# A fused perceiver kernel: order of the lag mixer and the gates, and a router that picks its experts on logits and scales them on GpSimd

## The chip, the cores and the metric

One Trainium2 chip, one core. The metric is the device time of one execution in microseconds; a kernel's time is the median of its runs. TensorE multiplies matrices into the eight PSUM banks, VectorE and ScalarE read them out, GpSimd works on SBUF only, SyncE's queue issues the DMAs.

## What is computed

Input: x of 8 x 64 tokens with 512 features, and a context of 8 x 256 x 128. Each of two layers adds a cross attention, a mixer and an MLP to x, each on the normalised x. The change lies wholly in the last two stages, cut here to what matters:

```
# L1 mixer: along the batch axis (8 steps), a causal filter per feature
k[d, l] = sum_n p*beta*gamma/4 * (1-p)^l ;  p = sigmoid(delta)*sigmoid(alpha)
x = x + silu(conv(norm(x), k))                 # 8 lags
# L1 MLP with LoRA experts
probs = softmax(xf @ Wr.T);  topw, topi = top_k(probs, 2)     # 8 experts
for e: h = silu(gate_base + xf@Ag.T@Bg.T*2) * (up_base + xf@Au.T@Bu.T*2)
       acc += (h @ Ad.T @ Bd.T * 2) * weight_e
x = x + silu(gate_base)*up_base @ Wd.T + acc
```

All arithmetic is fp32 to the eye of the reference: a matmul operand is split into a "high" part (rounded by a ScalarE copy into the fp32r type) and a "low" part (a VectorE or GpSimd subtraction), and each product is made of three matmuls (`three`, L467).

## The kernel before

The program is written out by hand: each engine has one block of code whose instructions it runs in order, and semaphores tie the blocks together. TensorE's block starts at L459, ScalarE's at L1075, VectorE's at L1402, GpSimd's at L1931, SyncE's queue at L399. The eight PSUM banks have a plan (`psum_plan`, L55): each result `x` has a bank and a turn; `begin(x)` on TensorE waits until the former user of the bank has freed it, `full(x)` and `emptied(x)` are what the readers and their followers wait for. `mixer_order` (L131) and `mlp_order` (L137) name the banks of the last two stages. X holds the 512 tokens as 4 tiles of 128; XT holds their transposes, high and low part.

*Mixer.* A normalised tile is transposed (`tokens2`, L871; results "T4"), split by ScalarE (`high_tile`) and VectorE (`low_tile`). For each of 4 feature chunks `c` and each lag `l`, `lag_products` (L875) multiplies by a diagonal matrix, in two halves `h` of 256 tokens: half 0 needs lags 0 to 3 (`near`) and half 1 all eight (`far` are 4 to 7). The results "YH" go through a silu on ScalarE (`mixed_silu`, L1323) into YM, back through a transpose (`mixed`, L892, results "TY"), and VectorE adds them to X and takes the statistics (`mixed_added`, L1803). After each pair of tiles comes the next normalisation: `scales(5, ...)`, `normalise` (L1460, L1462), the transposes `tokens3` (L897, results "T5") and their split. Between these, VectorE makes the low parts of the first two MLP weight chunks (`chunk_low`, L1815 and L1817) and of the router and expert input weights (agu, L1831).

*Router and expert inputs.* `router_logits(h)` (L930) multiplies the tokens of a half by Wr into "lt", ScalarE copies it out, four small transposes (L1035) make "lg" with tokens on the partitions, ScalarE copies that to `rt` in SBUF and VectorE starts: maximum, subtraction, exponent on ScalarE, sum, reciprocal and product (the softmax), then twice `largest` (L1852), which finds the largest probability and, by ranks, the first expert that has it. From these come four mask tiles of 128 x 512, all signalled by one semaphore (`masks_ready`): mask 0, the first expert's lanes; mask 1, second minus first, which turns the first expert's input into the second's; masks 2 and 3, the same experts with their weights. Meanwhile `expert_inputs` (L939) makes "ug" and "uu" (x times Ag and Au of all experts), which ScalarE copies into `mk[0]` and `mk[1]`. `mask_transposed(k)` (L949) turns a mask round; `um_masked` (L1899) multiplies it into an expert's input, and `um_highs` in ScalarE's order (L1386) and `um_low` (L1894) split it. The two input tiles of the first expert and the two of the second share two buffers, so the second pair waits for the first one's split.

*MLP loop.* For each of 11 chunks `f` of 128 hidden features: `base` (L955) makes gate and up (halves `early` and `late` of the tokens for f = 0 and 1), `expert(f, 1)` (L970) adds the first expert's input on the same banks, `expert(f, 2)` the difference to the second, and `expert_down` (L985) takes the results down into "z". Between these steps the same two banks are read: `gate` (L1369) is the silu on ScalarE, `gated` (L1874) the product on VectorE, `gated_high` (L1378) and `gated_low` (L1884) split it. The order of these gates is

```python
order = [(0, 0)]                              # L125, (chunk, 0 base / 1, 2 expert)
for f in range(NF):
    order += [(f, 1)] + ([(f + 1, 0)] if f + 1 < NF else []) + [(f, 2)]
```

`expert` waits, for f = 0, until the split inputs are there; and its `begin` waits for `gated` of the step before on the same banks. GpSimd makes the low part of chunks 2 to 10 (`low_rest`, L1938, L1941), and masks 2 and 3, once turned round, are copied by ScalarE to `mk[2]` and `mk[3]` right after gate 1, for use with z at the very end.

## Time and profile before

| what | value |
|---|---|
| runs | 576.42, 576.42, 576.87 us, median 576.42 |
| profiled execution | 575.97 us |
| its span, first to last instruction | 573.8 us |
| TensorE busy | 538.2 us, 94% of the span |
| VectorE, ScalarE, GpSimd busy | 363.5, 272.9, 150.3 us |
| mean granted TensorE clock | 0.999 |

The span is what the trace covers; the rest of the profiled execution's time lies around it. A timeline row gives start, duration, engine, line of the kernel, operation, output and inputs, and in brackets how long the engine stood idle before it and what released it. Matmuls overlap each other: a 512-column one shows 0.39 us, though one starts every 0.23 us.

### The profile page before, as it was taken

What the parts mean: (1) busy time and instruction counts of PE and PEld (TensorE: products, weight loads), DVE (VectorE), ACT (ScalarE), POOL (GpSimd) and SP (SyncE); (2) the same over time, 40 slices, a digit from 0 to 9 for tenths busy, and PEclk for the clock granted to TensorE, in tenths of its full rate; (3) what the DMA queues carried; (4) which work ended last, traced back from release to release, by engine and by line L of the source; (5) the groups of instructions that cost most, each with busy time, mean ns of one, the idle gap of its engine ahead of it and who ended that gap; (6) DMA issues with size and microseconds to landing.
All of it is one profiled execution on the core that took longest, in us unless ns stands there. A gap on an engine that the chain in (4) does not pass through costs nothing.

```text
span 573.8 us, 7762 instructions
## 1 busy us (share of the span) xinstructions
PE 538.2 (94%) x2910; PEld 430.9 (75%) x2910; DVE 363.5 (63%) x739; ACT 272.9 (48%) x508; POOL 150.3 (26%) x173
## 2 busy tenths in 40 slices
PE   5999999999899999999999989989797999999997
PEld 2665766867688877799799778779685777777775
DVE  4588489969879985565465479789557343454400
ACT  5875313358956245553553554443145454564200
POOL 5240200400846032121111135100020332596000
PEclk9999999999999999999999999999999999999999
DMA  8430223160070302401220020301004331110000
GB/s 346 193 147 1 107 114 146 51 243 1 0 284 2 116 41 73 175 1 58 100 93 1 1 93 0 140 2 50 1 1 192 124 138 69 50 51 1 2 37 37
DMA packets 7380, 47.08 MB, mean 82 GB/s; under 512 B 816, under 2 KB 1072, under 8 KB 4272
## 3 DMA queue, kind: packets, MB, share of 16 engines
q1 hardware_dynamic: 7344, 46.59, 21.4%
q8 instruction: 23, 0.38, 0.3%
q14 instruction: 13, 0.11, 0.1%
HBM read 45.54 MB, written 1.05 MB: 81 GB/s over the span
## 4 chain that ended last, share of the span: by engine, by line
PE 61%; DVE 25%; ACT 7%; issue 4%; DMA 1%; SPq 1%; POOL 0%; DVEq 0%; ACTq 0%
PE bank L469 12%; PE bank L471 11%; PE bank L470 11%; PE bank L558 3%; DVE STG L1882 2%; PE bank L683 2%; PE bank L808 2%; PE bank L1012 2%; PE bank L1013 2%; PE bank L1011 2%; PE bank L771 2%; DVE CONST L1568 2%; PE bank L732 2%; PE bank L480 1%; DMA STG<-in_wq 1%
## 5 line engine op out<-in xcount | busy, mean ns | idle before, releaser
L2002 POOL TENSOR_SCALAR PW<-PW,CONST 128x256 f32<-128x256 f32 x64 | 30.0, 482 | 119.5 <-DVE CONST L1785 109.5
L1941 POOL TENSOR_TENSOR RING<-STG,RING 128x512 fp32r<-128x512 f32 (+1 forms) x27 | 31.7, 1202 | 104.0 <-ACT RING L1342 62.1
L469 PE MATMUL bank<-XT,RING 128*128 128x512 f32 (+1 forms) x104 | 38.3, 369 | 5.0 <-DVE XT L1409 2.7
L1409 DVE TENSOR_TENSOR PTW<-bank,PTW 128x512 fp32r<-128x512 f32 x32 | 22.1, 690 | 32.8 <-ACT PTW L1080 32.8
L1882 DVE TENSOR_TENSOR STG<-STG,bank 128x512 f32<-128x512 f32 x33 | 22.5, 683 | 31.8 <-ACT STG L1376 31.7
L1308 ACT ACTIVATE PW<-bank,CONST 128x256 f32<-128x256 f32 x32 | 15.2, 475 | 51.5 <-DVE CONST L1772 51.4
L1970 POOL TENSOR_SCALAR STG<-STG,CONST 128x512 f32<-128x512 f32 x24 | 19.6, 840 | 73.5 <-DVE CONST L1576 73.5
L470 PE MATMUL bank<-XT,RING 128*128 128x512 f32 (+1 forms) x104 | 37.1, 357 | 0.0
L471 PE MATMUL bank<-XT,RING 128*128 128x512 f32 (+1 forms) x104 | 37.1, 357 | 0.0
L683 PE MATMUL bank<-FCT,XT 128*128 128x512 f32 x128 | 31.5, 397 | 0.7 <-ACT HB L1214 0.5
L711 PE MATMUL bank<-PJT,HT 128*128 128x512 f32 x128 | 30.4, 393 | 0.3 <-issue 0.3
L469 PE MATMUL bank<-WO,CC 128*128 128x512 f32 x64 | 26.4, 413 | 4.0 <-DVE CC L1409 2.4
L1889 DVE TENSOR_TENSOR HS<-STG,HS 128x512 fp32r<-128x512 f32 x22 | 18.7, 849 | 16.7 <-ACT HS L1381 16.7
L558 PE MATMUL bank<-STG 128*128 128x512 f32 x64 | 28.8, 593 | 0.0
L683 PEld LDWEIGHTS bank<-FCT,XT 128*128 128x128 f32 x128 | 23.4, 188 | 6.9 <-ACT HB L1214 0.9
L469 PEld LDWEIGHTS bank<-XT,RING 128*128 128x128 f32 x104 | 19.6, 189 | 11.6 <-DVE STG L1882 6.1
L711 PEld LDWEIGHTS bank<-PJT,HT 128*128 128x128 f32 x128 | 23.6, 188 | 5.8 <-ACT HB L1214 0.7
L1376 ACT ACTIVATE STG<-bank 128x512 f32<-128x512 f32 x33 | 19.6, 594 | 17.5 <-PE bank L471 14.7
L471 PE MATMUL bank<-WO,CC 128*128 128x512 f32 x64 | 25.1, 392 | 0.0
L470 PE MATMUL bank<-WO,CC 128*128 128x512 f32 x64 | 25.0, 391 | 0.0
L1381 ACT CAST HS<-STG 128x512 fp32r<-128x512 f32 x22 | 13.7, 621 | 21.9 <-DVE STG L1882 21.9
L1467 DVE TENSOR_TENSOR X<-X,bank 128x512 f32<-128x512 f32 x24 | 16.3, 678 | 11.4 <-PE bank L471 8.9
(309 smaller groups left out, 1590.5 us busy)
## 6 DMA issues: line engine op xcount, KB each, us to landing
STG<-in_queries SPq DMA_DIRECT2D x4, 2176.0 KB, 8.6
STG<-in_mlp SPq DMA_DIRECT2D x11, 704.0 KB, 4.1
STG<-in_values SPq DMA_DIRECT2D x4, 1280.0 KB, 6.1
STG<-in_fc SPq DMA_DIRECT2D x4, 1024.0 KB, 5.8
STG<-in_pj SPq DMA_DIRECT2D x4, 1024.0 KB, 4.8
STG<-in_fold_qk SPq DMA_DIRECT2D x1, 2048.0 KB, 11.9
STG<-in_fold_vo SPq DMA_DIRECT2D x1, 2048.0 KB, 7.5
WDF<-in_wd SPq DMA_DIRECT2D x2, 1024.0 KB, 6.8
```

What stands on the lines that cost most here:

```text
L469: pe.matmul(o, w[0], m[0], start=start, stop=False, skip_group_check=shared)
L470: pe.matmul(o, w[0], m[1], start=False, stop=False, skip_group_check=shared)
L471: return pe.matmul(o, w[1], m[0], start=False, stop=stop, skip_group_check=shared)
L558: last = pe.matmul(o[:, :], raw[:, 512 * k + P * n:512 * k + P * (n + 1)], raw[:, 2048 + 512 * k:2048 + 512 * (k + 1)], start=(k == 0), st ...
L683: last = pe.matmul(o[:, :], xt[:, s, k, P * t:P * (t + 1)], fct[:, k, 512 * n:512 * (n + 1)], start=(k == 0 and s == 0), stop=(k == KC - 1 ...
L711: last = pe.matmul(o[:, :], ht[:, t % 2, s, f, :], pjt[:, f, :], start=(f == 0 and s == 0), stop=(f == F0 // P - 1 and s == 1))
L1376: act.activation(sg[k % 2], psum(x)[:, :], ACT.Silu).then_inc(silu_made, 1)
L1409: dve.tensor_tensor(dst, psum(x)[:, :] if src is None else src, high.bitcast(F32), ALU.subtract).then_inc(*freed(x))
L1882: dve.tensor_tensor(hh[k % 2], sg[k % 2], bank[bank_of[x] + 1][:, :], ALU.mult).then_inc(*freed(x))
L1941: last = pool.tensor_tensor(dst[:, s], raw[:, s], high[:, s].bitcast(F32), ALU.subtract)
L1970: last = pool.tensor_scalar(stg4[:, i, s], stg4[:, i, s], wtot[:, at + 3:at + 4], MAGIC, ALU.mult, ALU.add)
L2002: last = pool.tensor_scalar(pw[:, b % 4, i, :], pw[:, b % 4, i, :], mxs[:, u + 4 + i:u + 5 + i], 1.0, ALU.mult, ALU.mult)
```

## The change

It has these parts.

- Mixer, TensorE: `mixed(0)` and `mixed(1)` go ahead of `lag_products(1, 1, far)`. The near lags of half 1 are no longer done chunk by chunk: lag 3 of all chunks first, then `tokens3(0)`, then lags 1 and 2 of all chunks, `tokens3(1)`, and lag 0 last.
- Mixer, ScalarE: the two silus of half 1 come behind the high parts of tokens 0 and 1. VectorE: `chunk_low(1)` moves behind the next normalisation, agu's low part behind the low parts of tokens 0 and 1.
- Router, TensorE: `router_logits(0)` goes ahead of `tokens3(2)`; `expert_inputs(0)` is done in two halves, one ahead of `router_logits(1)` and one behind; the banks of "T5" 2 and "lt" are given out accordingly.
- Router, VectorE: it reads the logits from PSUM, takes their maximum away and picks the first and second expert by equality with zero; there is no probability in that path. Mask 0 is signalled as soon as it is made, then mask 1. The exponent (ScalarE, into `rt[4]`) and its sum and reciprocal (`weight_sums`, VectorE, after gate 1) come later, and GpSimd makes the two weighted masks, straight into `mk[2]` and `mk[3]`, once it has the low part of chunk 2.
- TensorE transposes mask 0 ahead of the late base quarters, mask 1 after one of them, and masks 2 and 3 in the loop, in f = 1. `base(1, 1, late)` goes behind `expert(0, 1)`.
- Each expert's input tiles have buffers of their own (`mk[0]` and `mk[1]` become those of the second expert), and the waits between them are loosened. `gated(0)` stands between `um_low(0)` and `um_low(1)`, `gated(1)` ahead of `gated_low(0)`. ScalarE's copies of masks 2 and 3 move from gate 1 to gate 6. SyncE's DMA of `bd` waits for `um_split` 4.

```diff
@@ -136,7 +136,7 @@
 def mlp_order():
-    order = [(("T5", 2), 6), (("T5", 3), 7), (("lt",), 4), (("ug",), 6), (("lg",), 5), (("uu",), 7)]
+    order = [(("lt",), 4), (("T5", 2), 5), (("T5", 3), 7), (("ug",), 6), (("lg",), 5), (("uu",), 7)]
@@ -913,19 +914,21 @@
             lag_products(1, 0, far, True, False)
-            lag_products(1, 1, far, True, False)
             mixed(0)
             mixed(1)
+            lag_products(1, 1, far, True, False)
             lag_products(1, 2, far, True, False)
...
-            lag_products(1, 0, near, False, True)
-            lag_products(1, 1, near, False, True)
-            lag_products(1, 2, near, False, True)
+            for c in range(KC):
+                lag_products(1, c, near[3:], False, False)
             tokens3(0)
+            for c in range(KC):
+                lag_products(1, c, near[1:3], False, False)
             tokens3(1)
-            lag_products(1, 3, near, False, True)
+            for c in range(KC):
+                lag_products(1, c, near[:1], False, True)
...
             def mask_transposed(k):
+                if k < 2:
+                    pe.wait_ge(masks_ready, k + 1)
+                else:
+                    pe.wait_ge(weights_ready, k - 1)
                 o = begin(("tm", k))
...
-                    last = pe.transpose(o[:, P * t:P * (t + 1)], maskt[:, k, t, :], ident)
+                    src = maskt[:, k, t, :] if k < 2 else mk[:, k, P * t:P * (t + 1)]
+                    last = pe.transpose(o[:, P * t:P * (t + 1)], src, ident)
...
             pe.wait_ge(agu_split, 1)
+            router_logits(0)
             tokens3(2)
             tokens3(3)
-            router_logits(0)
+            expert_inputs(0, early)
...
             router_logits(1)
-            expert_inputs(0)
+            expert_inputs(0, late)
...
             expert_inputs(1)
+            mask_transposed(0)
             base(0, 0, late)
+            mask_transposed(1)
             base(0, 1, late)
             base(1, 0, late)
-            pe.wait_ge(masks_ready, 1)
-            mask_transposed(0)
-            mask_transposed(1)
-            base(1, 1, late)
-            mask_transposed(2)
-            mask_transposed(3)
             for f in range(NF):
                 expert(f, 1)
+                if f == 0:
+                    base(1, 1, late)
                 if 0 < f < NF - 1:
@@ -1056,6 +1064,9 @@
                     base(f + 1, 1)
+                if f == 1:
+                    mask_transposed(2)
+                    mask_transposed(3)
                 expert(f, 2)
@@ -1348,21 +1358,22 @@
...
-            mixed_silu(0)
+            mixed_silu(0, 0)
+            mixed_silu(0, 1)
             for t in (2, 3):
                 high_tile("T4", t, xt_high)
-            mixed_silu(1)
             for t in (0, 1):
                 high_tile("T5", t, xt_high)
+            mixed_silu(1, 0)
+            mixed_silu(1, 1)
             chunk_high(2)
...
+            act.activation(small[:, 33:34], minus_magic, ACT.Exp)
             copy_out(logits_t[0:E1, :], ("lt",), psum(("lt",))[0:E1, :])
-            act.activation(small[:, 33:34], minus_magic, ACT.Exp)
             copy_out(mk[:, 0, :], ("ug",))
-            copy_out(rt[:, 0, :, :], ("lg",), psum(("lg",))[:, 0:T * E1].rearrange("p (t e) -> p t e", t=T))
-            act.wait_ge(rt_ready, 1)
-            act.activation(rt[:, 0, :, :], rt[:, 0, :, :], ACT.Exp).then_inc(rt_exp, 1)
+            act.wait_ge(*emptied(("lg",)))
+            act.activation(rt[:, 4, :, :], rt[:, 0, :, :], ACT.Exp).then_inc(rt_exp, 1)
             act.activation(small[:, 34:35], minus_magic, ACT.Silu)
             copy_out(mk[:, 1, :], ("uu",))
...
+            def um_highs(k):
+                act.wait_ge(um_made, k + 1)
+                act.copy(um[:, k, 0, :], (sg[1], hh[1], mk[:, 0, :], mk[:, 1, :])[k]).then_inc(um_high, 1)
+            um_highs(0)
             gate(0)
...
+            um_highs(1)
+            gated_high(0)
+            um_highs(2)
+            um_highs(3)
             for k in range(1, len(gates)):
                 gated_high(k)
-                if k == 1:
+                if k == 6:
                     for i in (2, 3):
@@ -1822,15 +1837,15 @@
...
-            chunk_low(1)
             mixed_added(0)
             normalise(nx, 0, 2)
+            chunk_low(1)
+            for t in (0, 1):
+                low_tile("T5", t, xt_high, 5 * T + t + 1)
             dve.wait_ge(agu_high, 1)
             dve.tensor_tensor(agu[:, 1, :], STG[:, 6144:7200], agu[:, 0, :].bitcast(F32), ALU.subtract).then_inc(agu_split, 1)
-            for t in (0, 1):
-                low_tile("T5", t, xt_high, 5 * T + t + 1)
             mixed_added(2)
@@ -1839,44 +1854,47 @@
...
+            dve.wait_ge(*full(("lg",)))
+            link(dve.tensor_reduce(m4[0], logits, AX_X, ALU.max))
+            dve.tensor_tensor(below, logits, over(m4[0], E1), ALU.subtract).then_inc(*freed(("lg",)))
             dve.wait_ge(*emptied(("lg",)))
...
+            def first_of(src, onehot):
+                link(dve.scalar_tensor_tensor(out=onehot, in0=src, scalar=0.0, in1=ranks, op0=ALU.is_equal, op1=ALU.mult))
...
+            def lower_ranks(k, src):
+                dve.tensor_scalar(maskt[:, k, :, :].rearrange("p t (e r) -> p (t e) r", r=R),
+                                  over(src.rearrange("p t e -> p (t e)"), R), 2.0, None, ALU.mult).then_inc(masks_ready, 1)
+            first_of(below, first)
+            lower_ranks(0, first)
+            link(dve.scalar_tensor_tensor(out=rest, in0=first, scalar=-1e30, in1=below, op0=ALU.mult, op1=ALU.add))
+            link(dve.tensor_reduce(m4[3], rest, AX_X, ALU.max))
+            link(dve.tensor_tensor(rest, rest, over(m4[3], E1), ALU.subtract))
+            first_of(rest, second)
+            dve.tensor_tensor(step, second, first, ALU.subtract).then_inc(chosen, 1)
+            dve.wait_ge(chosen, 1)
+            lower_ranks(1, step)
+            def weight_sums():
+                dve.wait_ge(rt_exp, 1)
+                link(dve.tensor_reduce(m4[1], rt[:, 4, :, :], AX_X, ALU.add))
+                dve.reciprocal(m4[2], m4[1]).then_inc(weights_summed, 1)
...
-            um_tile = (sg[1], hh[1])
+            um_tile = (sg[1], hh[1], mk[:, 0, :], mk[:, 1, :])
...
-                dve.tensor_tensor(um[:, k, 1, :], um_tile[k % 2], um[:, k, 0, :].bitcast(F32), ALU.subtract).then_inc(um_split, 1)
+                dve.tensor_tensor(um[:, k, 1, :], um_tile[k], um[:, k, 0, :].bitcast(F32), ALU.subtract).then_inc(um_split, 1)
...
-                dve.tensor_tensor(um_tile[k % 2], mk[:, k % 2, :], psum(("tm", k // 2))[:, :], ALU.mult).then_inc(um_made, 1)
-            gated(0)
+                    dve.wait_ge(um_made, k - 1)
+                dve.tensor_tensor(um_tile[k], mk[:, k % 2, :], psum(("tm", k // 2))[:, :], ALU.mult).then_inc(um_made, 1)
             um_masked(0)
             um_low(0)
+            gated(0)
             um_low(1)
             um_masked(3)
-            gated_low(0)
             um_low(2)
             um_low(3)
-            for k in range(1, len(gates)):
+            gated(1)
+            gated_low(0)
+            gated_low(1)
+            weight_sums()
+            for k in range(2, len(gates)):
                 gated(k)
@@ -2010,9 +2031,22 @@
             pool.wait_ge(normed, 6 * T)
+            p_, first, second, m4 = rt[:, 4, :, :], rt[:, 2, :, :], rt[:, 3, :, :], small[:, 8:12]
+            def lower_weights(k, src):
+                link(pool.tensor_tensor(src, src, p_, ALU.mult))
+                pool.tensor_scalar(mk[:, k, :].rearrange("p (e r) -> p e r", r=R),
+                                   over(src.rearrange("p t e -> p (t e)"), R), 2.0, None, ALU.mult).then_inc(weights_ready, 1)
             for f in range(2, NF):
                 low_rest(ring[:, (f + 1) % 3, 1, :], STG[:, 2048 * (f % 2):2048 * (f % 2) + CH], ring[:, (f + 1) % 3, 0, :]).then_inc(ring_split, 1)
+                if f == 2:
+                    pool.wait_ge(weights_summed, 1)
+                    pool.wait_ge(chosen, 1)
+                    link(pool.tensor_tensor(p_, p_, over(m4, E1), ALU.mult))
+                    lower_weights(2, first)
+                    lower_weights(3, second)
                 if f >= 8:
...
```

In lines left out, the old router code (`largest`, the four masks, L1845 to L1872) goes, `mixed_silu` takes one bank at a time, `expert_inputs` takes a slice of the tokens, ScalarE's `gate(1)` waits for `um_split` 2 instead of 3 and VectorE's `gated(1)` for 2 instead of 4.

## Rows read from the trace of the kernel before

**Rows 1.** The page of the kernel before, its first line

```profile
span 573.8 us, 7762 instructions
```

**Rows 2.** Windows view: stretch, its us, then busy us of PE, PEld, DVE, ACT, POOL, clock

```profile
385.20:442.40 57.20, 49.33 (x371) 44.63 (x369) 39.35 (x104) 22.63 (x37) 3.51 (x3) 1.00 0.16 59
...
442.40:573.80 131.40, 125.47 (x533) 99.23 (x533) 49.02 (x66) 49.72 (x70) 44.61 (x35) 1.00 0.16 57
```

**Rows 3.** Timeline of TensorE, 392 to 462: start us, us, instruction, idle before

```profile
392.78 0.36 PE L886 MATMUL bank<-XT,LAGH 128*128 128x256 f32 x1
...
394.15 1.09 PE L480 MATMUL bank<-CONST,YM 128*128 128x128 f32 x8
...
402.11 1.03 PE L480 MATMUL bank<-CONST,NX 128*128 128x128 f32 x8
...
407.26 0.36 PE L469 MATMUL bank<-XT,RING 128*128 128x256 f32 x1 [2.69 <-DVE XT L1409]
...
415.62 1.06 PE L480 MATMUL bank<-CONST,NX 128*128 128x128 f32 x8 [1.50 <-issue]
...
418.33 0.28 PE L469 MATMUL bank<-XT,AGU 128*8 128x256 f32 x1 [0.27 <-DVE XT L1409]
...
422.61 0.41 PE L1035 MATMUL bank<-CONST,STG 8*128 8x8 f32 x4
...
437.46 0.51 PE L980 MATMUL bank<-UM,RING 128*128 128x512 f32 x1 [2.57 <-DVE STG L1882]
...
440.31 0.50 PE L980 MATMUL bank<-UM,RING 128*128 128x512 f32 x1 [0.45 <-DVE STG L1882]
...
442.36 0.49 PE L469 MATMUL bank<-XT,RING 128*128 128x512 f32 x1 [0.39 <-DVE STG L1882]
...
448.62 0.39 PE L980 MATMUL bank<-UM,RING 128*128 128x512 f32 x1
...
452.33 0.50 PE L469 MATMUL bank<-XT,RING 128*128 128x512 f32 x1
```

**Rows 4.** Timeline of VectorE, 393 to 451, same columns

```profile
393.12 1.62 DVE L1817 TENSOR_TENSOR RING<-STG,RING 128x1408 fp32r<-128x1408 f32 x1
...
394.84 0.69 DVE L1467 TENSOR_TENSOR X<-X,bank 128x512 f32<-128x512 f32 x1
...
400.40 1.00 DVE L1462 TENSOR_SCALAR NX<-X,CONST 128x512 f32<-128x512 f32 x2
...
416.90 1.29 DVE L1409 TENSOR_TENSOR XT<-bank,XT 128x512 fp32r<-128x512 f32 x2 [0.93 <-ACT XT L1080]
...
423.43 0.19 DVE L1845 TENSOR_REDUCE small<-CONST 128x4 f32<-128x32 f32 x1 [5.24 <-ACT CONST L1084]
...
423.64 0.19 DVE L1846 TENSOR_TENSOR CONST<-CONST,small 128x32 f32<-128x32 f32 x1
...
429.34 0.43 DVE L1868 TENSOR_SCALAR MASKT<-CONST 128x512 f32<-128x512 f32 x1
...
430.86 1.28 DVE L1904 TENSOR_TENSOR STG<-STG,bank 128x512 f32<-128x512 f32 x2 [0.49 <-PE bank L952]
...
439.57 0.69 DVE L1882 TENSOR_TENSOR STG<-STG,bank 128x512 f32<-128x512 f32 x1 [0.71 <-ACT STG L1376]
...
450.90 0.78 DVE L1889 TENSOR_TENSOR H0T<-STG,H0T 128x512 fp32r<-128x512 f32 x1 [0.76 <-ACT H0T L1381]
```

**Rows 5.** Timeline of ScalarE, 416 to 439, same columns

```profile
416.28 1.07 ACT L1080 CAST XT<-bank 128x512 fp32r<-128x512 f32 x2 [8.85 <-PE bank L480]
...
437.97 1.07 ACT L1084 COPY STG<-bank 128x512 f32<-128x512 f32 x2
```

**Rows 6.** Costliest groups of the page: GpSimd on 512 elements

```profile
L1970 POOL TENSOR_SCALAR STG<-STG,CONST 128x512 f32<-128x512 f32 x24 | 19.6, 840 | 73.5 <-DVE CONST L1576 73.5
```

**Rows 7.** Timeline of GpSimd, 39 to 42 us

```profile
39.95 1.34 POOL L1954 TENSOR_SCALAR CONST<-CONST 128x128 f32<-128x128 f32 x1 [6.00 <-ACT CONST L1164]
...
41.38 0.32 POOL L1955 TENSOR_TENSOR CONST<-CONST 128x64 f32<-128x64 f32 x1
```

More of the change, by code:

```diff
@@ L1381, in gated_high @@
                 act.copy(h0t[:, 0, f, :] if n == 0 else hs[n - 1][:, 0, :], hh[k % 2]).then_inc(hs_high, 1)
+            def um_highs(k):
+                act.wait_ge(um_made, k + 1)
+                act.copy(um[:, k, 0, :], (sg[1], hh[1], mk[:, 0, :], mk[:, 1, :])[k]).then_inc(um_high, 1)
+            um_highs(0)
             gate(0)
-            for k in range(4):
-                act.wait_ge(um_made, k + 1)
-                act.copy(um[:, k, 0, :], (sg[1], hh[1])[k % 2]).then_inc(um_high, 1)
-                if k == 1:
-                    gated_high(0)
+            um_highs(1)
+            gated_high(0)
+            um_highs(2)
+            um_highs(3)
             for k in range(1, len(gates)):
@@ L1839, in _ @@
                 low_tile("T5", t, xt_high, 5 * T + t + 1)
-            p_, tmp, first, second = rt[:, 0, :, :], rt[:, 1, :, :], rt[:, 2, :, :], rt[:, 3, :, :]
+            logits = psum(("lg",))[:, 0:T * E1].rearrange("p (t e) -> p t e", t=T)
+            below, first, second = rt[:, 0, :, :], rt[:, 2, :, :], rt[:, 3, :, :]
+            rest, step = rt[:, 1, :, :], rt[:, 5, :, :]
             m4 = [small[:, 4 * k:4 * k + 4] for k in range(6)]
+            ranks = expert_rank.unsqueeze(1).broadcast_to([P, T, E1])
@@ L1856, in largest @@
                 link(dve.tensor_reduce(m4[5], onehot, AX_X, ALU.max))
                 link(dve.tensor_tensor(onehot, onehot, over(m4[5], E1), ALU.is_equal))
-            largest(p_, m4[3], first)
-            link(dve.scalar_tensor_tensor(out=tmp, in0=first, scalar=-2.0, in1=p_, op0=ALU.mult, op1=ALU.add))
-            largest(tmp, m4[4], second)
-            link(dve.tensor_tensor(tmp, second, first, ALU.subtract))
-            masks = []
-            for k, src in enumerate((first, tmp, first, second)):
-                if k >= 2:
-                    link(dve.tensor_tensor(src, src, over(m4[3 + k - 2], E1), ALU.mult))
-                last = dve.tensor_scalar(maskt[:, k, :, :].rearrange("p t (e r) -> p (t e) r", r=R),
-                                         over(src.rearrange("p t e -> p (t e)"), R), 2.0, None, ALU.mult)
-                if k < 3:
-                    link(last)
@@ L1872, in _ @@
-            last.then_inc(masks_ready, 1)
+            def lower_ranks(k, src):
[5 more added lines that the diff above has]
+            link(dve.tensor_reduce(m4[3], rest, AX_X, ALU.max))
```

43 lines of the change are left out of this document (16 added, 27 removed).

## The prediction

> **What bounds the kernel now.** I read the page first [rows 1]: one span of 573.8 us; the profiled execution took 575.97, so 2.17 us lie around the span, and the median of the three runs is 576.42, 0.45 above it. Then the windows view [rows 2]. The change touches only what follows the last attention output, from 385.2 us on. From there to 442.4 (mixer, router, first expert step) TensorE is busy 49.33 of 57.20 us: 7.87 us of it are waits. The remaining 131.4 us (the steady MLP loop and the end) have 5.93 us of waits spread thinly. TensorE's granted clock is 1.00, the 2.4 GHz level, in both. So the order of TensorE's work sets the time, plus the places where it stands.
>
> The TensorE timeline names those places [rows 3]: 2.69 us at 407.26 (for the low halves of the transposed tokens 0 and 1), 1.50 at 415.62 (for normalised tokens 2), 0.27 at 418.33, 2.57 at 437.46 (second expert of f=0), 0.45 at 440.31 and 0.39 at 442.36. Nearly all of them are the ends of VectorE/ScalarE chains. In the steady loop 15 matmuls of 0.23 us from 448.62 end at 452.03 and the next starts at 452.33: a gap of 0.3 us per round.
>
> **The change, part by part.** I follow TensorE from wait to wait, with all times in the old trace's clock.
>
> *Mixer.* `mixed(0)`, `mixed(1)` go ahead of `lag_products(1, 1, far)`, which takes 1.37 us (392.78 to 394.15 holds one such group) [rows 3], so they start at 392.78; their ScalarE input is older than that. VectorE now adds them before `chunk_low(1)`, whose 1.62 us stood directly ahead of the add at 394.84 [rows 4]. A result of four transposes reaches the next engine 0.66 us after they start (415.62 to 416.28 [rows 3, 5]), so the add starts at 393.42, 1.42 earlier. The normalisation starts at 398.98 instead of 400.40 [rows 4]; its first tile is ready 0.5 later, and `tokens3(0)` goes at 399.6. TensorE gets there at 399.15 (a third of the near lags is ahead of it) and stands 0.45. `tokens3(0)` takes 0.48 with the change of weights, 24 lag matmuls at 0.12 take 2.9, so `tokens3(1)` goes at 402.97, 0.86 later than the pair's 402.11. But ScalarE no longer has the silus of the second half ahead of the two token casts: cast at 403.65, low half 0.62 after that (416.28 to 416.90 [rows 4, 5]), 0.69 long, so the low half is out at 404.96 and `base(0, 0, early)` starts at 405.2, against 407.26: **2.06 us gained**. `chunk_low(1)` (399.98 to 401.6) and the first token's low half fit before 404.27; the lag matmuls end at 404.9, the silus at 405.7, and `mixed(2)` wants them at 406.7. These three are costed at nothing under that cover; a slip of 1 us in the silus would begin to show.
>
> *Token round 2.* All up to `tokens3(2)` moves by 2.06: it goes at 413.56 instead of 415.62, being set by VectorE's chain from `mixed(2)`. The 12 matmuls of `router_logits(0)` (1.4 us) now fill the 1.5 us wait ahead of it, and half of `expert_inputs(0)` (1.45 us) takes their old place behind it. The wait for the low halves stays (418.33 becomes 416.27). Behind it 1.4 us of router and 1.45 us of the second half remain, where there were 1.4 and 2.79. So the transposed logits start at 419.2 instead of 422.61 [rows 3]: **3.4 us**, of which 1.34 are new.
>
> *Router.* Before, the logits passed through a ScalarE copy, the reduction began at 423.43, and all four masks were signalled together after 429.34 + 0.43. A small VectorE step costs 0.21 to 0.22 (423.43 to 423.64) [rows 4]. After: VectorE reads the bank at 419.8; two steps, three steps and one mask of 0.43 put mask 0 at 421.4; seven further steps, one hand-over and 0.45 put mask 1 at 423.35. TensorE ends `expert_inputs(1)` at 422.4, transposes mask 0, does a late base quarter to 424.35, transposes mask 1, and does two more quarters to 427.7. Neither mask is late: 1.0 us of slack on each. The exp table is loaded in an idle stretch of ScalarE, so the exponent and the silu table are done by 422.0, before the `uu` copy at 422.65.
>
> *First expert step.* The new critical chain starts at the end of `base(0, 1, late)`, 426.25: silu 426.45, VectorE `gated(0)` 427.08, `um_low(1)` to 428.4, `um_masked(2)` and `(3)` (1.28 for the two [rows 4]) to 429.65, `um_low(2)`, `(3)` to 431.1, then `gated(1)` 431.1 to 431.75. TensorE: `expert(0, 1)` at 427.85 to 429.35, `base(1, 1, late)` to 430.8, then it stands 1.0 us and starts `expert(0, 2)` at 431.84, against 437.46 [rows 3]: **5.6 us** in all. Its low halves and `expert_down(0, 1)` follow without a wait. Next `gated(2)`: before, ScalarE copied two mask banks ahead of its silu (437.97, 1.07 us [rows 5]); these copies go to the sixth gate, inside the loop, where ScalarE is busy 49.72 of 131.4 us [rows 2]. VectorE has two steps of `weight_sums` (0.4 us) ahead of it. It starts at 433.6, against 439.57 [rows 4]: 5.97. From here the chain is the old one, so `base(2, 0)` starts at 436.39 instead of 442.36: **5.97 us**.
>
> *Masks 2 and 3.* Their eight transposes (0.79 us, 0.87 with the change of weights) leave the stretch before the first expert, whose gain is in the times above, and come behind `base(2, 1)`, in the steady loop. There the 0.3 us gap hides part: **0.57 us lost**. Bounds: 0.87 (nothing hidden) and 0. They wait for GpSimd. It starts at 433.65 with three 128x32 products and two 512-wide scalings. The trace has none of 32 elements; one of 64 took 0.32 [rows 7] and a 512-wide one 0.84 [rows 6], together 2.9 with hand-overs, so the weights are there at 436.5, and TensorE asks at 448.62 - 5.97 = 442.65 [rows 3]. From above: the 128x128 one took 1.34 [rows 7]; at that cost per element a 512-wide scaling would take 5.4, and the five would end at 445.4, 2.7 us late. I take 0, since the 512-wide row is the nearest.
>
> Sum: 5.97 - 0.57 = 5.4 us off 575.97, or 570.6 for a profiled execution; as the median stood 0.45 above it, I forecast **571.0**.
>
> **A shared port.** `gated_low(2)` lies on the chain to `base(2, 0)` while GpSimd does its new work. Beside a GpSimd subtraction the same step took 0.78 [rows 4], against the 0.69 of a 512-wide step at 439.57: 0.09 us, which I count as nothing. The Trainium skill ("SBUF — State Buffer", Who interferes with whom) says that a VectorE instruction with two SBUF inputs and a GpSimd instruction that reads SBUF exclude each other for the whole instruction. By it the sum would be 4.6 us, since one 0.84 us scaling could stand in front. The rows so far bear out the small figure.
>
> **The rivals.**
> 1. *The new GpSimd work delays VectorE's chain.* `gated_low(2)` waits for a whole scaling of 0.84 us [rows 6]: gain 4.6, 571.8. For: the two instructions overlap in time by my schedule. Against: the 0.09 us above. The page's rule above is this case.
> 2. *The order in f=0 costs more.* `um_low(1)` stands behind `gated(0)`, and ScalarE's second high copy behind `gate(0)`. If handovers or reads of PSUM by the small steps cost 2 us more there than in my chain (some ten handovers), the gain is 3.4: 573.0.
> 3. *Slower.* TensorE reaches the transposes of masks 2 and 3 at 442.65, and all experts' and base work is queued behind them. If GpSimd finishes them later than 442.65 + 5.4 + 1.2 = 449.2, the kernel is slower than before (at 451, 578.2). From 433.65 that is over 15 us for five operations; even the dearest row gives 11.8 (2.7 late, 573.7). For: no row shows such shapes. Against: all rows.
> 4. *It is hidden.* The waits of the steady loop are paced by something other than TensorE, so that an earlier start is given back: 576.4. For it: TensorE still waits 5.93 us there. Against: a gap of 0.3 us per round of 9.97 us (442.36 to 452.33) [rows 3], and VectorE and ScalarE busy 38% of those 131.4 us each [rows 2].
>
> **How the numbers follow.** Forecast 0.69, rival 1 0.14, rival 2 0.10, rival 3 0.03, rival 4 0.04. The range runs from 569.6 (masks 2 and 3 wholly hidden, and the small steps each a little cheaper: 0.57 and 0.8) to 573.4, which takes in rivals 1 and 2. A measurement can tell about 0.2% (1.15 us) from no change. Faster by over that: the forecast, rivals 1 and 2, 0.93. Within: 0.04. Slower: 0.03.
>
> **What would show it.** TensorE's waits between 385.2 and `base(2, 0)` fall from 7.87 to about 2.5; `base(0, 0)` starts near 405.2, the transposed logits near 419.2, `expert(0, 2)` near 431.8, `base(2, 0)` near 436.4; no TensorE wait ahead of mask transposes 2 and 3; the round with them is 0.6 longer than its neighbours. The forecast is wrong if a wait over 1.5 us stands in the f=0 or f=1 steps, or ahead of those transposes.

## The result and the profile after

| | runs (us) | median |
|---|---|---|
| before | 576.42, 576.42, 576.87, 577.26 | 576.64 |
| changed kernel | 568.81, 568.81, 569.29, 571.33 | 569.05 |

The ratio is 0.9875 (95% interval 0.9853 to 0.9898): 7.6 us faster. The direction was right, the size was not: 571.0 was forecast, and the median lies below the stated range (569.6 to 573.4). The profiled execution of the changed kernel is the one of 571.33 us.

Two windows of its trace show where that one lost time. Columns: stretch, its us, busy us of PE, PEld, DVE, ACT and POOL (with instructions), TensorE's granted clock, DMA share, GB/s.

```profile
55.00:62.00 7.00, 5.07 (x15) 2.51 (x14) 4.01 (x6) 2.80 (x6) 2.66 (x9) 0.78 0.00 0
62.00:66.00 4.00, 4.00 (x32) 3.41 (x32) 0.16 (x1) 2.24 (x6) 0.85 (x3) 0.95 0.00 0
```

TensorE's clock fell there (0.50 from 59 to 62 us), long ahead of the changed part. So the changed kernel was run again (below): 569.12 to 569.72, median 569.27, and the profiled one of 569.72 has a clock of 1.00 throughout. Rows of "after" are from that trace. Its page begins:

```profile
span 567.7 us, 7788 instructions
PE 539.5 (95%) x2922; PEld 432.1 (76%) x2922; DVE 361.9 (64%) x732; ACT 273.1 (48%) x507; POOL 153.5 (27%) x178
```

The windows view, with the same columns:

```profile
384.90:442.10 57.20, 55.36 (x403) 49.85 (x402) 39.33 (x100) 24.73 (x37) 8.37 (x9) 1.00 0.18 62
442.10:567.70 125.60, 119.72 (x515) 94.91 (x512) 47.23 (x63) 47.74 (x68) 43.44 (x35) 1.00 0.17 58
```

In a stretch as long as that of [rows 2], TensorE waits 57.20 - 55.36 = 1.84 us instead of 7.87 (about 2.5 was forecast up to `base(2, 0)`). The steady part keeps its waits (5.88, before 5.93). GpSimd does 8.37 us in the first stretch instead of 3.51: the two weighted masks, and low parts that now fall inside.

The timeline of TensorE, with the steps of [rows 3]:

```profile
399.33 0.66 PE L481 MATMUL bank<-CONST,NX 128*128 128x128 f32 x4 [0.25 <-DVE NX L1477]
...
404.91 0.36 PE L470 MATMUL bank<-XT,RING 128*128 128x256 f32 x1 [0.17 <-issue]
...
413.22 1.11 PE L481 MATMUL bank<-CONST,NX 128*128 128x128 f32 x8
...
415.97 0.28 PE L470 MATMUL bank<-XT,AGU 128*8 128x256 f32 x1 [0.21 <-DVE XT L1424]
...
418.89 0.41 PE L1045 MATMUL bank<-CONST,STG 8*128 8x8 f32 x4
...
431.28 0.50 PE L989 MATMUL bank<-UM,RING 128*128 128x512 f32 x1 [0.76 <-DVE STG L1900]
...
435.67 0.50 PE L470 MATMUL bank<-XT,RING 128*128 128x512 f32 x1 [0.37 <-DVE STG L1900]
...
441.95 0.82 PE L961 MATMUL bank<-CONST,STG 128*128 128x128 f32 x6
```

The wait of 2.69 us at `base(0, 0, early)` is 0.17 now, that of 1.50 at `tokens3(2)` is gone, and that of 2.57 at `expert(0, 2)` is 0.76. The transposes of masks 2 and 3 start without a wait.

The whole trace moves by some us from execution to execution in code that no edit touches: over the 14 profiles of this study the first lag product starts between 384.41 and 388.00. The windows view shows most of the reason. Seven of the 14 have a fall of the clock to 0.50 for some 3 us somewhere ahead of it, such as the one above, and start it at 386.02 to 388.00; the seven without start it at 384.41 to 385.22. So I compare traces by the **section** from there to the start of the last two matmuls (one row of the timeline). It is 184.46 us before, 178.49 in the first trace of the changed kernel and 178.57 in the second: 5.9 us shorter. The medians differ by 7.6 (7.2 in the second set of runs). Two questions follow: are the parts worth what I said, and where do the other 1.3 to 1.7 us come from?

### The profile page after: what moved, and what is told of

It reads as the page before. It is cut to its first block, busy times and chain, and to the rows that moved or that the text cites. A ratio compares the mean times of both kernels' runs of the same rounds, so it can differ in the third digit from the quotient of the medians.

```text
span 569.4 us, 7788 instructions
## 1 busy us (share of the span) xinstructions
PE 540.6 (95%) x2922; PEld 432.5 (76%) x2922; DVE 361.5 (63%) x732; ACT 273.2 (48%) x507; POOL 153.5 (27%) x178
## 4 chain that ended last, share of the span: by engine, by line
PE 60%; DVE 27%; ACT 7%; issue 4%; DMA 1%; SPq 0%; POOL 0%; DVEq 0%; ACTq 0%
PE bank L470 12%; PE bank L472 10%; PE bank L471 10%; PE bank L559 3%; PE bank L684 2%; DVE STG L1900 2%; PE bank L809 2%; PE bank L1022 2%; PE bank L1021 2%; PE bank L1020 2%; PE bank L772 2%; PE bank L733 2%; DVE CONST L1583 2%; DMA STG<-in_wq 1%; PE bank L481 1%
## 5 line engine op out<-in xcount | busy, mean ns | idle before, releaser
L559 PE MATMUL bank<-STG 128*128 128x512 f32 x64 | 30.4, 620 | 0.0
L1091 ACT CAST XT<-bank 128x512 fp32r<-128x512 f32 x24 | 13.0, 595 | 31.4 <-PE bank L481 31.3
```

What stands on the lines that cost most here:

```text
L559: last = pe.matmul(o[:, :], raw[:, 512 * k + P * n:512 * k + P * (n + 1)], raw[:, 2048 + 512 * k:2048 + 512 * (k + 1)], start=(k == 0), st ...
```

## Experiments

Each is given with its section, and was run beside the kernel before, whose median stood at 576.5 to 576.7 each time. The first theory was the prediction's: a better order removes waits, and each is worth its length. Its rival came up with the spread of the runs: something in the kernel before costs time in most executions, but not in the profiled one.

### The changed kernel again, and its halves

`e1_after_again` has no edit.

> The changed kernel once more, unedited. Theory A (the gain above the forecast sits between the lag products and the MLP loop, where the steps were each a little cheaper than in my chain): the span before the lag products is as in the kernel before, 385.2 us within 0.3, and from their start to the end it is 182 us or less, against 188.6. Theory B (part of the gain, 1 to 1.6 us, lies ahead of the lag products, in code that the change does not edit): the lag products start at 384.2 or earlier and the rest takes 182.7, as in the first profile of the changed kernel. Time by both: 568.5 to 569.5.

Median 569.27 (569.12 to 569.72), ratio 0.9879 (0.9855 to 0.9902), section 178.57. The first lag product starts at 384.92, within 0.3 us of the 385.22 before, as theory A said; but the rest takes 182.8 us, not the 182 or less that A wanted. So the section gives 5.9 us, and not the whole 7.2 to 7.6. The 17 runs of the kernel before beside it run from 575.03 to 578.85: seven between 575.03 and 575.62, one at 576.37, nine from 576.48 up. Of the changed kernel's eight runs seven lie at 568.81 to 569.72, and the eighth (571.33) is the one with the early fall of the clock. **The kernel before has two groups; the changed one has one.** The granted clocks that go with the runs separate the groups. Over the 80 runs of the kernel before beside all experiments, the 25 up to 576.02 have 0.997 to 1.000, and 53 of the 55 from 576.09 up have 0.991 to 0.996.

`e2_mixer_only` is the kernel before with only the mixer's new order (TensorE's, ScalarE's, VectorE's):

```diff
+            mixed(0)
+            mixed(1)
             lag_products(1, 1, far, True, False)
-            mixed(0)
-            mixed(1)
...
+            for c in range(KC):
+                lag_products(1, c, near[3:], False, False)
             tokens3(0)
```

> The kernel before with the mixer's part alone (order of mixed, lags and tokens on TensorE, of silus and token casts on ScalarE, of chunk 1, agu and tokens on VectorE). By the forecast's first term 2.06 us less than before, 574.6, with base(0, 0) of the early tokens starting 22.0 to 20.0 us after the start of the lag products (22.04 before). Rival: the wait for normalised tokens 0 takes it back: over 575.5. If theory B is right and any edit moves the early part, the time is 573.5 or less.

Median 573.46 (573.21 to 573.80, six runs), ratio 0.995 (0.9931 to 0.9969). In the trace `base(0, 0, early)` starts 19.99 us after the first lag product, before 22.04: 2.05 us, as the sum had it (2.06), and the section is 1.95 shorter. The median fell by 3.02, and the spread is gone. So removing this wait is worth about 1 us more than its trace says. All six runs have a granted clock of 0.997; the profiled one shows the fall behind the second wait, of 2.57 us (0.50 from 436 to 439 us). The time is also the one that theory B of the expectation gave (573.5 or less), but `e4_spare_semaphores` and `e5_one_wait_filled` speak against B's reason, that any edit moves the early part.

`e3_all_but_mixer` is the reverse: the changed kernel with the mixer's old order on all three engines.

> The changed kernel with the mixer's part undone. By the forecast's terms 5.4 - 2.06 = 3.3 us less than before, 573.3. By what the changed kernel measured (7.6 in all), if the mixer's 2.06 is right: 571.1. If the two parts are not additive (the router's part needs tokens early), the sum of the gains of this kernel and of the mixer alone differs from 7.6 by over 1 us.

571.17, 571.26, 571.45, 572.75, 573.08 and 574.67, median 572.10, ratio 0.9924 (0.99 to 0.9947): the spread is back with the old mixer. The three low runs have a granted clock of 1.000, the others 0.997, 0.997 and 0.994. The parts add up: 4.38 us here and 3.02 in `e2_mixer_only` make 7.40, beside 7.2 to 7.6 for the whole. The profiled run is the highest, and its windows behind the 2.69 us wait read:

```profile
408.00:409.00 1.00, 0.55 (x2) 0.58 (x3) 0.20 (x1) 0.63 (x1) 0.00 (x0) 0.63 0.00 0
409.00:411.00 2.00, 2.00 (x12) 2.00 (x10) 0.00 (x0) 0.00 (x0) 0.00 (x0) 0.50 0.00 0
411.00:412.00 1.00, 1.00 (x8) 1.00 (x8) 0.00 (x0) 0.00 (x0) 0.00 (x0) 0.66 0.00 0
```

The clock is at its lower level, 1.2 GHz, for some 3 us from where TensorE resumes (at 408.45). The section of this trace is 182.01, 3.4 longer than the changed kernel's: the mixer's 2 and 1.4 for the fall.

`e4_spare_semaphores` asks whether the numbering of semaphores alone (the change adds some) moves the time:

```diff
+        spare = [sem("spare0"), sem("spare1")]
```

> The kernel before with two semaphores more that nobody uses, as the changed kernel has two more and so other semaphore numbers behind them. Theory A: 576.6, within 0.3 us. Theory B in the form that numbering or placing of the program moves the early part: differs from before by over 0.6 us.

Median 576.82, ratio 1.001 (0.9996 to 1.0023): nothing. Its profiled run (578.5) happens to be a high one of what is in effect the kernel before, so it shows what the first trace did not. Its TensorE timeline:

```profile
408.37 0.55 PE L470 MATMUL bank<-XT,RING 128*128 128x256 f32 x1 [2.69 <-DVE XT L1410]
408.71 0.42 PE L471 MATMUL bank<-XT,RING 128*128 128x256 f32 x1
...
411.07 1.31 PE L481 MATMUL bank<-CONST,YM 128*128 128x128 f32 x8
412.13 0.36 PE L470 MATMUL bank<-XT,RING 128*128 128x256 f32 x1
```

and its windows there:

```profile
407.00:408.00 1.00, 0.00 (x0) 0.00 (x0) 1.00 (x2) 1.00 (x2) 0.00 (x0) 1.00 0.00 0
408.00:409.00 1.00, 0.63 (x3) 0.67 (x4) 0.11 (x1) 0.54 (x1) 0.00 (x0) 0.60 0.00 0
409.00:410.00 1.00, 1.00 (x6) 1.00 (x6) 0.00 (x0) 0.00 (x0) 0.00 (x0) 0.50 0.00 0
410.00:411.00 1.00, 1.00 (x6) 1.00 (x6) 0.00 (x0) 0.00 (x0) 0.00 (x0) 0.50 0.00 0
411.00:412.00 1.00, 1.00 (x9) 1.00 (x8) 0.02 (x1) 0.00 (x0) 0.00 (x0) 0.69 0.00 0
```

A matmul of 256 columns starts every 0.21 us instead of every 0.12. The 12 of them and the eight transposes take 411.07 - 408.37 = 2.70 and 1.06 us; at the upper level 1.51 and 0.79. That is **1.46 us** for one such fall, and the section is 1.42 longer than before's. (Another fall, at 16 to 19 us, put this run still higher.)

### Filling the wait

`e5_one_wait_filled` leaves the wait's work and order as they are, and gives TensorE 20 matmuls that nobody reads while it waits for the low halves (`base(0, 0, early)` still starts 22.04 us after the first lag product):

```diff
+            for _ in range(20):
+                pe.matmul(bank[4][:, 0:HALF], LAGH[:, 0:P], LAGH[:, 0:HALF], start=True, stop=True,
+                          skip_group_check=True)
```

> The kernel before; in the 2.69 us wait ahead of base(0, 0) TensorE does 20 matmuls of 256 columns (2.4 us) whose result nobody reads. Nothing else changes. Theory C: in many executions of the kernel before, the granted clock halves after this wait and costs about 1.4 us (seen in the profiles e3 and e4, where base(0, 0, early) took 2.70 us and not 1.51), so the removed waits were worth more than their length. Then this kernel, though it waits just as long, is 0.6 to 1.3 us faster in the median, and its runs lie closer together. Rival D: the drops come anywhere and are not tied to this wait: 576.5 as before. By the forecast's reckoning (a wait costs its length): 576.5 as well.

Median 575.44 (575.18 to 576.16, 12 runs) against 576.70 beside it, ratio 0.998 (0.9968 to 0.9991). Of the 29 runs of the kernel before, nine were under 576.0 and twenty at 576.50 to 578.41; of these twelve, eleven are under 576.0 and none above 576.16. **Useless work made the kernel 1.26 us faster (interval 0.5 to 1.8), by taking its upper group away.** The timeline shows the filling, and the windows behind it the clock:

```profile
403.63 2.56 PE L930 MATMUL bank<-LAGH 128*128 128x256 f32 x20
406.48 0.36 PE L469 MATMUL bank<-XT,RING 128*128 128x256 f32 x1 [0.29 <-DVE XT L1412]
```

```profile
408.00:412.00 4.00, 4.00 (x37) 4.00 (x36) 3.18 (x7) 0.00 (x0) 0.00 (x0) 1.00 0.00 0
...
437.00:438.00 1.00, 1.00 (x5) 0.77 (x4) 0.65 (x1) 1.00 (x3) 0.00 (x0) 0.65 1.02 422
438.00:440.00 2.00, 2.00 (x6) 1.62 (x5) 0.72 (x2) 1.25 (x4) 0.00 (x0) 0.50 1.02 418
```

The second wait, of 2.57 us ahead of `expert(0, 2)`, is followed by such a fall too.

`e6_two_waits_filled` adds ten matmuls of 512 columns in that second wait.

```diff
+                if f == 0:
+                    pe.wait_ge(um_made, 4)
+                    for _ in range(10):
+                        pe.matmul(bank[4][:, :], ring[:, 1, 0, 1024:1152], ring[:, 1, 0, 0:512], start=True, stop=True,
+                                  skip_group_check=True)
```

> The same, with ten matmuls of 512 columns (2.3 us) also in the 2.57 us wait ahead of the second expert of f = 0. Theory C: at or a little below e5 (in e2 a drop after this wait cost about 0.3 to 0.5 us on the way to base(2, 0)), 575.0 to 575.5, and all of the difference between the measured gain of 7.4 us and the 5.9 us that the traces show from the lag products on is gone: the changed kernel is then 5.8 to 6.1 us below this one. Rival D: 576.5.

Median 575.52 (575.03 to 577.16), ratio 0.9988 (0.9975 to 1.0): no more than the first alone. The changed kernel is 6.25 us below this one in the median, a little outside the 5.8 to 6.1 expected, and 5.83 by section. The fall behind the second wait costs nothing here; as I read it, because TensorE waits for VectorE again soon after (0.45 and 0.39 us in [rows 3]).

`e9_filled_all_but_mixer` is `e3_all_but_mixer` with the 20 matmuls in its first wait.

> The kernel of e3 (all of the change but the mixer's part, so the 2.69 us wait is back), with that wait filled as in e5. Theory C: all runs lie at the lower group of e3, 571.2 to 571.5, instead of a median of 572.1 with runs up to 574.7; the difference to the changed kernel is then the wait's own part, 2.05 us. Rival D: as e3.

571.10, 571.13, 571.22, 571.63, ratio 0.9917 (0.9903 to 0.9932): all at the lower group of `e3_all_but_mixer`, whose median was 572.10. What is left against the changed kernel, 571.18 - 569.27 = 1.91 us, is the mixer's own part without the clock; the sections give 180.58 - 178.57 = 2.01.

### Single parts

`e7_router_order_undone` puts `expert_inputs(0)` back behind `tokens3(2)`, in one piece, and `router_logits(0)` behind the transposes.

```diff
-            router_logits(0)
-            expert_inputs(0, early)
...
+            router_logits(0)
...
-            expert_inputs(0, late)
+            expert_inputs(0)
```

> The changed kernel with TensorE's order of router_logits(0) and of expert_inputs(0) as before (in one piece, and the logits behind tokens3(3)). By the forecast 1.34 us more than the changed kernel, 570.6: the 1.5 us wait ahead of tokens3(2) is back, with nothing in it. Rival: the saving was an illusion of the chain, since the router's result has slack: under 569.7. By theory C a wait of 1.5 us is not followed by a drop (none is seen in six profiles), so no more than 570.9.

Median 570.93 (seven runs, 570.45 to 574.07), 1.66 above `e1_after_again`; section 1.32 longer, where the sum had 1.34. (The profiled run is the highest: its clock fell at 60 to 64 us, in untouched code.) The wait is back, and no fall of the clock follows this shorter one:

```profile
416.34 1.07 PE L481 MATMUL bank<-CONST,NX 128*128 128x128 f32 x8 [1.50 <-issue]
```

```profile
416.00:418.00 2.00, 1.66 (x15) 1.48 (x16) 1.07 (x3) 0.99 (x2) 1.22 (x1) 1.00 0.00 0
418.00:420.00 2.00, 1.75 (x16) 1.13 (x15) 0.91 (x2) 1.57 (x3) 2.00 (x3) 1.00 0.00 0
```

`e8_late_weights` makes rival 3 true: GpSimd does each scaling four times, so that masks 2 and 3 come late.

```diff
+                for _ in range(3):
+                    link(pool.tensor_scalar(mk[:, k, :].rearrange("p (e r) -> p e r", r=R),
+                                            over(src.rearrange("p t e -> p (t e)"), R), 2.0, None, ALU.mult))
```

> The changed kernel with three more 512-wide scalings on GpSimd ahead of each of the two weighted masks (same result). One takes 1.49 us in the trace of the changed kernel, so the last mask is ready 8.9 us later, at 445.9, and TensorE, which asks at 442.3, stands 3.6 us ahead of the transposes of mask 3. By my third rival that wait is paid in full: 572.6 to 572.9. If theory C holds, the clock halves after it in some or all executions: up to 574.3, and the runs are spread by over 1 us. Rival: the loop's gaps take it up, under 571.

Median 575.31 (574.91 to 577.04, 12 runs), 6.04 above the changed kernel, section 6.08 longer, and more than the 572.6 to 574.3 expected. TensorE's timeline:

```profile
448.49 1.12 PE L961 MATMUL bank<-CONST,STG 128*128 128x128 f32 x4 [4.49 <-POOL STG L2041]
449.26 0.78 PE L989 MATMUL bank<-UM,RING 128*128 128x512 f32 x1
449.83 0.63 PE L990 MATMUL bank<-UM,RING 128*128 128x512 f32 x1
```

and its windows:

```profile
448.00:449.00 1.00, 0.51 (x3) 0.51 (x4) 0.00 (x0) 0.00 (x0) 1.00 (x2) 0.56 0.00 0
449.00:450.00 1.00, 1.00 (x5) 0.90 (x4) 0.00 (x0) 0.00 (x0) 1.00 (x2) 0.50 0.00 0
450.00:451.00 1.00, 1.00 (x4) 0.81 (x3) 0.00 (x0) 0.00 (x0) 1.00 (x2) 0.50 0.00 0
451.00:452.00 1.00, 1.00 (x4) 0.73 (x4) 0.00 (x0) 0.03 (x1) 0.87 (x1) 0.73 0.00 0
```

A wait of 4.49 us, put where there had been none, is paid at its length and again behind it: `expert(1, 2)` takes 449.26 to 451.77, 2.51 us, instead of 1.47 (442.74 to 444.21), the transposes 0.77 instead of some 0.4. The three add up to 5.9 of the 6.04. All twelve runs have a granted clock of 0.993 to 0.997, where seven of the changed kernel's eight have 0.999 or 1.000. So the mechanism of rival 3 is real and costs the wait's length, as it was priced, and 1.4 us more for the clock; in the changed kernel the masks have 4.9 us of slack.

`e10_filled_copies_moved` is `e5_one_wait_filled` with ScalarE's copies of masks 2 and 3 at gate 6.

```diff
-                if k == 1:
+                if k == 6:
```

> The kernel of e5 (the kernel before, first wait filled), with one more part of the change: ScalarE's two copies of the mask banks moved from gate 1 to gate 6. By my chain gate 2's silu starts up to 1 us earlier, the product behind it 0.75 us earlier (VectorE's low half is then ahead of it), so 574.7 against 575.44. Rival: gate 2's product was waiting on something else and nothing moves, 575.4.

Median 575.43 (574.44 to 577.51), equal to `e5_one_wait_filled`. Two runs of twelve show a gain. In the profiled one the clock stands at 0.50 behind the second wait, and the 0.8 us that the copies would free go to the slow matmuls:

```profile
436.00:437.00 1.00, 0.30 (x1) 0.30 (x2) 0.65 (x1) 0.32 (x1) 0.00 (x0) 1.00 0.98 389
437.00:438.00 1.00, 1.00 (x5) 0.74 (x4) 0.60 (x1) 0.80 (x2) 0.00 (x0) 0.73 1.03 428
438.00:440.00 2.00, 2.00 (x6) 1.62 (x5) 1.25 (x3) 1.11 (x2) 0.00 (x0) 0.50 1.02 421
```

`e12_both_filled_copies_moved` fills the second wait as well. If the clock hid the saving, it must now appear.

> The kernel of e10 with the second wait (2.57 us) filled too. In e10 two of twelve runs were at 574.5 and the others at 575.2 and above, and its profile shows the clock at half for 3 us behind that second wait. Theory C: TensorE, slowed there, was what base(2, 0) waited for, and hid the 0.75 us that the moved copies save; with the wait filled the lower group is the rule: 574.4 to 574.8 in the median. Rival: the copies save nothing, and 574.5 were chance: 575.2 to 575.5 as in e5 and e6.

Median 574.69 (574.09 to 576.47), ratio 0.9974 (0.9963 to 0.9985): 0.74 below `e10_filled_copies_moved`. Against `e6_two_waits_filled` the section is 0.78 shorter (183.62, 184.40). It does appear. Four of the twelve runs still lie at 575.87 to 576.47. They have a granted clock of 0.997, the other eight 1.000, and the profiled run (576.13) is one of the four. Its clock is at 1.00 behind both filled waits; it fell in untouched code, where that of the first trace of the changed kernel fell:

```profile
58.00:59.00 1.00, 1.00 (x7) 0.63 (x6) 0.46 (x1) 0.81 (x2) 0.76 (x3) 0.79 0.00 0
59.00:61.00 2.00, 2.00 (x4) 0.84 (x3) 0.00 (x0) 0.27 (x1) 1.59 (x6) 0.50 0.00 0
```

Such a fall is priced by the 14 profiles. From the matmul behind the wait at 57 to 59 us to the one behind the wait at 150 to 153 us it is 93.70 to 93.76 us in the four with a fall there, and 92.02 to 92.11 in the other ten: 1.6 to 1.7 us.

`e11_input_masks_first` tries for a version better than both: in f = 0, ScalarE's and VectorE's work for the second expert's inputs goes ahead of the gate.

```diff
-            gate(0)
-            gated_high(0)
...
+            gate(0)
+            gated_high(0)
...
-            gated(0)
...
+            gated(0)
```

> The changed kernel with another order in the first expert step: ScalarE splits the second input tile ahead of gate 0, VectorE makes um_low(1) and the second expert's two products ahead of gated(0), gated_low(0) stands ahead of gated(1), and weight_sums follows gate 2. VectorE stood idle 1.73 us ahead of gated(0). By the chain the 0.76 us wait ahead of expert(0, 2) falls to about 0.1, weight_sums' 0.4 us leave gate 2, and base(2, 0) starts 0.9 us earlier: 568.4. Rival: the loop's gaps take back up to half: 568.8.

Median 569.68 (568.88 to 570.02). The section is 177.76, 0.81 shorter than that of `e1_after_again`: `expert(0, 2)` starts at 45.55 instead of 46.36 after the first lag product. But the part ahead of it took 1.1 us more in the profiled run (start at 386.02, not 384.92). The clock is at 0.50 there from 337 to 339 us, in untouched code: at 334 us that run is 0.41 ahead of `e1_after_again`. The median missed the 568.4 expected, and four runs can't tell it from that of the changed kernel. By section it is the shortest of all; by time it is not shown to be.

## Why the forecast was right in kind and too small

To put the trace of after on the clock of [rows 3], add 0.30 (385.22 - 384.92).

| step | forecast | measured | before |
|---|---|---|---|
| `tokens3(0)` | 399.6 | 399.63 | |
| `base(0, 0, early)` | 405.2 | 405.21 | 407.26 |
| `tokens3(2)` | 413.56 | 413.52 | 415.62 |
| router logits transposed | 419.2 | 419.19 | 422.61 |
| `expert(0, 1)` | 427.85 | 427.73 | |
| `expert(0, 2)` | 431.84 | 431.58 | 437.46 |
| `base(2, 0)` | 436.39 | 435.97 | 442.36 |
| cost of masks 2 and 3 | 0.57 | 0.50 | |

**Mixer.** Right to 0.01 us, and shown alone by `e2_mixer_only` and `e9_filled_all_but_mixer`. The low parts and silus costed at nothing delayed nothing.

**Router order.** 1.34 forecast, 1.32 measured by undoing it.

**Router and first expert step.** `base(2, 0)` starts 6.39 us earlier (57.14 and 50.75 after the first lag product), forecast 5.97. The order of events is the one forecast; each handover cost a little less than I took, 0.26 us of it by `expert(0, 2)` and 0.16 behind it. VectorE's rows of the router, and its row for `gated_low(2)`:

```profile
419.34 0.19 DVE L1863 TENSOR_REDUCE small<-bank 128x4 f32<-128x32 f32 x1 [3.52 <-PE bank L1045]
...
420.46 0.43 DVE L1874 TENSOR_SCALAR MASKT<-CONST 128x512 f32<-128x512 f32 x1
...
422.37 0.43 DVE L1874 TENSOR_SCALAR MASKT<-CONST 128x512 f32<-128x512 f32 x1
...
434.33 0.69 DVE L1907 TENSOR_TENSOR H0T<-STG,H0T 128x512 fp32r<-128x512 f32 x1 [0.76 <-ACT H0T L1392]
```

With 0.43 for each mask, and 0.30 to get to the old clock, mask 0 is there at 421.2 and mask 1 at 423.1, 0.2 ahead of the forecast, and the step that reads PSUM at 419.34 costs the 0.19 of [rows 4]. With `expert(0, 2)` 0.26 ahead as well, that settles rival 2: nothing was lost there.

**Masks 2 and 3.** 10.60 us from `base(2, 0)` to `base(3, 0)` instead of 9.97, of which the next round gives 0.13 back: 0.50. GpSimd's work was under-priced:

```profile
433.06 0.24 POOL L2047 TENSOR_TENSOR CONST<-CONST,small 128x32 f32<-128x32 f32 x1 [15.86 <-DVE small L1890]
433.38 0.25 POOL L2037 TENSOR_TENSOR CONST<-CONST 128x32 f32<-128x32 f32 x1
433.73 1.49 POOL L2038 TENSOR_SCALAR STG<-CONST 128x512 f32<-128x512 f32 x1
435.19 0.25 POOL L2037 TENSOR_TENSOR CONST<-CONST 128x32 f32<-128x32 f32 x1
435.53 1.49 POOL L2038 TENSOR_SCALAR STG<-CONST 128x512 f32<-128x512 f32 x1
```

A scaling takes 1.49 us where I took 0.84 from [rows 6]. It was hidden: TensorE asks at 441.95, 4.9 us after the end at 437.02. The price is the operation's own, not VectorE's doing: in `e8_late_weights` the one at 446.94 takes 1.49 us while VectorE does nothing.

**Rival 1, the shared port.** `gated_low(2)` at 434.33 lies wholly inside GpSimd's scaling of 433.73 to 435.22 and takes 0.69 us, its ordinary time. By the rule of the Trainium skill ("SBUF — State Buffer", Who interferes with whom) it should have stood until the scaling ended. The trace does not bear that out for this pair, and the measurement decides. The two engines are not wholly free of each other, though. In `e8_late_weights` one scaling that starts 0.08 us behind such a VectorE step takes 1.97 us instead of 1.49, and one such step inside a scaling takes 0.86 instead of 0.69:

```profile
439.87 0.69 DVE L1907 TENSOR_TENSOR HS<-STG,HS 128x512 fp32r<-128x512 f32 x1 [0.76 <-ACT HS L1392]
439.95 1.97 POOL L2041 TENSOR_SCALAR STG<-CONST 128x512 f32<-128x512 f32 x1
445.67 0.86 DVE L1907 TENSOR_TENSOR H0T<-STG,H0T 128x512 fp32r<-128x512 f32 x1 [0.75 <-ACT H0T L1392]
```

**Rivals 3 and 4.** Rival 3's mechanism is real (`e8_late_weights`) but needs 4.9 us more on GpSimd. One of its figures was wrong: masks ready at 451, 8.35 us behind TensorE's 442.65, would give 571.0 + 8.35 = 579.4, and not 578.2. Rival 4 is out: the rounds behind the masks take 9.95 to 9.97 us and twice 10.36 to 10.37, as before, and the earlier start goes through to the end.

**The step that failed** is the last one, "5.4 us off 575.97", "as the median stood 0.45 above it, I forecast 571.0". It has two errors. With the first alone the time would have been 576.42 - 5.89 = 570.5, inside the range; the second took it out.

- The size of the schedule's part: 5.89 by section instead of 5.40.
- The larger one: a removed TensorE wait was priced at its length in one profiled execution, and the median's 0.45 was carried over to the changed kernel. That execution had, by luck, the upper clock throughout ([rows 2]). In over half of the executions of the kernel before the clock falls to its lower level behind the 2.69 us wait, at 1.4 us each, as the rows of `e4_spare_semaphores` show. That share is an estimate from the times: 20 of the 29 runs beside `e5_one_wait_filled` lie above 576.0, and of the 36 with that wait filled (`e5_one_wait_filled`, `e6_two_waits_filled`, `e10_filled_copies_moved`) still seven do, which leaves 0.5 to 0.6 for this wait. Filling the wait alone takes 1.26 us off the median. The changed kernel's wait there is 0.17 us, and no fall follows it.

Together: 5.89 + 1.26 = 7.15, beside 7.2 in the second set of runs and 7.6 in the first. That it fits so closely is luck in part, since the interval on the 1.26 is 0.5 to 1.8. The remaining 0.4 of the first is no more than the interval on its ratio (0.9853 to 0.9898, 2.6 us wide). The kernel before therefore has two floors, and a clean run of each kernel gives 575.03 to 575.6 against 568.8 to 569.7: some 6 us, the schedule's share.

That the fall follows from TensorE standing idle is shown three ways: by filling a wait (`e5_one_wait_filled`, `e9_filled_all_but_mixer`, `e12_both_filled_copies_moved`), by making one (`e8_late_weights`) and by removing one (`e2_mixer_only`). The Trainium skill ("TensorE: Matmul & The Clock Gate", HAM oscillation — how this bites in real kernels) likewise tells of gaps in TensorE's work that lower its clock. The rows agree in kind: 0.50 is granted behind the 2.69 us wait. I should have weighed that against the waits of 2.69 and 2.57 us, and did not. Why the same wait is followed by a fall in one execution and not in the next stays open. Of the three profiles with the 2.69 us wait unfilled, `e3_all_but_mixer` and `e4_spare_semaphores` have the fall behind it, and both also have one at 15 to 19 us, which the kernel before has not; of the five with the 2.57 us wait unfilled, `e2_mixer_only`, `e5_one_wait_filled` and `e10_filled_copies_moved` have the fall, and the other two have not. That is too few to read a condition from.

## What to carry to other kernels

Look at the single runs before pricing anything from one profile: two groups of times 1.4 us apart mean that a profile of the lower group hides a cost, here a fall of TensorE's clock behind a wait of 2.6 us. Such a wait is worth more than its length, and where it can't be removed, matmuls that nobody reads can fill it. Compare traces by the section that the edit touches, since the part ahead of it varied by 3.6 us between executions, and look at the granted clock in windows of 1 us over the whole span before giving a difference to the edit.

## What the hardware did that I had not expected

- A TensorE wait of 2.57 to 2.69 us is followed in 5 of the 8 cases in these profiles by some 3 us at half clock (1.46 us lost behind the first wait), and the one of 4.49 us as well. In the front part, which no edit touches, waits of 1.91 to 2.06 us at 15 or 58 us are followed by one in 6 of 8 cases, and those of 1.77 to 1.84 us there and at 150 us in none. Nor is the wait of 1.50 us, in eight profiles. But `e11_input_masks_first` shows a fall at 336 us behind waits of only 1.02 and 0.60. So the length of the last wait alone does not decide it. The fall is recorded from about where TensorE resumes, or some 1 us after, not while it stands.
- A fall costs nothing where another engine sets the pace right behind it (`e6_two_waits_filled`), and then hides gains made there (`e10_filled_copies_moved`).
- GpSimd's scaling of 512 elements from an operand of 32 spread over them takes 1.49 us, against 0.84 for a plain one of 512 [rows 6]; its products of 32 elements take 0.24 to 0.25.
- The start of the last stages, in code that is the same in all kernels, lay anywhere in 3.6 us, and a fall of the clock ahead of it parts the early starts (384.41 to 385.22) from the late ones (386.02 to 388.00). It is not all: the first 59 us of `e7_router_order_undone` are 1.5 us longer than those of `e1_after_again` with no fall in them.
